# A quantised feed-forward stage rewritten: steps of four row tiles, scale arithmetic on four columns, relu and square on ScalarE, codes transposed in fp32

**Trace summary.** One profiled execution on the slowest core, in us unless ns is written; L12 is line 12 of the kernel. 1 busy time (PEld: TensorE's weight loads), 2 busy tenths in 40 slices (PEclk: granted clock), 3 DMA queues, 4 the chain that ended last, 5 costly groups with the idle time before them and its releaser, 6 DMA issues. The chain is left out here.

```text
span 4603.5 us, 87631 instructions
## 1 busy us (share of the span) xinstructions
PE 4004.7 (87%) x29003; PEld 2732.5 (59%) x29034; DVE 2843.5 (62%) x6892; ACT 2020.1 (44%) x3627; POOL 992.5 (22%) x1840
## 2 busy tenths in 40 slices
PE   5999999554555999999979999999989999999999
PEld 3555555233333555555545555555568888888888
DVE  5666666699996777777755666666643333333333
ACT  2555555355553555545544555555432222222222
POOL 3444344000001223323223444444310000000000
PEclk8999999766666999999988999999999999999999
DMA  2000000000000000000000000000020000000000
GB/s 92 12 11 11 9 11 8 24 0 0 0 0 15 10 9 9 11 9 9 7 9 10 19 18 18 15 17 18 24 81 28 15 27 14 27 14 27 14 28 14
DMA packets 79347, 80.23 MB, mean 17 GB/s; under 512 B 4880, under 2 KB 76560, under 8 KB 79248
## 3 DMA queue, kind: packets, MB, share of 16 engines
q1 hardware_dynamic: 79248, 78.91, 5.5%
HBM read 53.73 MB, written 25.17 MB: 17 GB/s over the span
## 5 line engine op out<-in xcount | busy, mean ns | idle before, releaser
L621 DVE TENSOR_REDUCE a_neg_max<-psum 128x2 f32<-128x512 f32 x512 | 329.3, 686 | 187.9 <-PE psum L791 186.6
L1293 DVE TENSOR_REDUCE d_neg_max<-psum 128x2 f32<-128x256 f32 (+1 forms) x512 | 261.5, 553 | 279.6 <-PE psum L1456 277.5
L621 DVE TENSOR_REDUCE c_neg_max<-psum 128x2 f32<-128x512 f32 x512 | 329.0, 685 | 137.5 <-PE psum L791 136.6
L521 ACT ACTIVATE c_exps<-psum 128x512 f32<-128x512 f32 x512 | 277.9, 595 | 246.9 <-PE psum L813 246.9
L521 ACT ACTIVATE a_exps<-psum 128x512 f32<-128x512 f32 x512 | 277.9, 595 | 206.1 <-PE psum L813 205.8
L1196 ACT ACTIVATE d_exps<-psum 128x512 f32<-128x512 f32 (+1 forms) x512 | 223.2, 488 | 284.2 <-PE psum L1483 284.1
L2312 PE MATMUL psum<-e_hidden_l,e_e_l_high 128*128 128x512 f32 x1024 | 321.0, 395 | 0.0
L791 PE MATMUL psum<-c_k_by_parity,c_q_high_low 32*128 32x512 f32 x1536 | 289.5, 445 | 5.2 <-DVE c_neg_max L621 5.2
L810 PE MATMUL psum<-a_q_by_parity,a_k_stationary 32*128 32x512 f32 x1536 | 270.7, 432 | 23.2 <-ACT a_exps L521 22.5
L791 PE MATMUL psum<-a_k_by_parity,a_q_high_low 32*128 32x512 f32 x1536 | 266.1, 435 | 10.1 <-DVE a_neg_max L621 10.0
L810 PE MATMUL psum<-c_q_by_parity,c_k_stationary 32*128 32x512 f32 x1536 | 265.3, 440 | 3.6 <-ACT c_exps L521 2.8
(11 more groups left out here) (375 smaller groups left out, 10336.5 us busy)
## 6 DMA issues: line engine op xcount, KB each, us to landing
x_all<-in_x_dram SPq DMA_DIRECT2D x4, 2048.0 KB, 15.8
a_ctx<-in_ctx_t_dram SPq DMA_DIRECT2D x32, 256.0 KB, 2.7
c_ctx<-in_ctx_t_dram SPq DMA_DIRECT2D x32, 256.0 KB, 2.7
x_rows<-d_x SPq DMA_DIRECT2D x32, 256.0 KB, 2.2
out_dram<-d_y SPq DMA_DIRECT2D x32, 256.0 KB, 2.3
e_x<-x_rows SPq DMA_DIRECT2D x16, 512.0 KB, 4.3
e_y<-out_dram SPq DMA_DIRECT2D x16, 512.0 KB, 3.9
out_dram<-e_y SPq DMA_DIRECT2D x16, 512.0 KB, 3.2
```

The costliest lines, as they stand in the source:

```text
L521: s_.activation(EX[:, t], st_bank[t % 3], ACT.Exp).then_inc(exp_done, 1)
L621: v.tensor_reduce(NM[:, :, t, r, m], sc_bank[u % 3].rearrange("p (e k) -> p e k", e=2), AX.X, ALU.max, negate=True).then_inc(sc_used, 1)
L1293: v.tensor_reduce(NM[:, :, t, r, m], sc_bank[u % 3][:, 0:512 if t else 256].rearrange("p (e k) -> p e k", e=2), AX.X, ALU.max, negate=True ...
```

**Old kernel.**

- median of three runs: 4608.29 us (4605.59 to 4613.78)
- the profiled execution: 4605.38 us, span 4603.5 us
- PE / DVE / ACT / POOL busy over the span: 87% / 62% / 44% / 22%
- `bit_ffn` in that span: from 853.7 us to 1433.9 us

**Computes.**

```python
def bitlinear(x, norm_w, w):
    x_norm = rmsnorm(x, norm_w)
    x_q = x_norm + jax.lax.stop_gradient(activation_quant(x_norm) - x_norm)   # 127 / max|x|, round, / scale
    w_q = w + jax.lax.stop_gradient(weight_quant(w) - w)                      # round(w / mean|w|) in -1, 0, 1
    return jnp.einsum('bsd,hd->bsh', x_q, w_q)
h = bitlinear(x, norm1_w, w1)                                 # 256 -> 1024
h = act_scale * jnp.square(jax.nn.relu(h)) + act_bias
y = bitlinear(h, norm2_w, w2)                                 # 1024 -> 256
```

**Modification.** The pipeline's unit becomes a quad, four tiles: `step(p, n)` for p = -1 to 16, in the step of quad p the front of quad p+2 and the middle of quad p on DVE, the transposes and first products of quad p+1 and the second ones of quad p-1 on PE, and on ACT what belongs to those. The row statistics and scales of a quad are 128x4 tiles, so one small operation serves four tiles; each is followed by a wait for its own end (`m_link`, `f_link`). The first normalisation is one operation, (x - mean) * n1; 1/rms goes into the scale. relu's square goes from DVE to ACT as `Square`: act_scale's root is folded into the row's scale, its sign into n2 and the bias. The codes stay as RND + code in fp32 until after the transposes: PE transposes fp32 (`ident_f` in place of `ident_b`), and the ACT copy out of PSUM takes RND off and makes bf16; `QB`, `Q2B` and their operations go. The second codes' PSUM buffer `T2` has two banks (fp32), still one buffer; `YB` has two halves of one bank, and an update of x waits for both halves of a pair. SP loads n1 first and n2 last; the first quad's codes are made before the weights.

```diff
+        K = 4
+        NQ = NT // K
...
-            TB = PS[:, 0, 0:P].bitcast(BF16)
+            TB = PS[:, 0, :]
-            T2B = PS[:, 5, :].bitcast(BF16)
-            YB = PS[:, 6, 0:D]
+            T2 = PS[:, 5:7, :].rearrange("p k f -> p (k f)")
+            YB = [PS[:, 7, n * D:(n + 1) * D] for n in range(2)]
...
                 # ACT
+                def codes2(q, k):
+                    t = 4 * q + k
                     act.wait_ge(q2t_ready, t + 1)
+                    if known(t, 2):
+                        act.wait_ge(y_ready, t - 1)
+                    s_.activation(Q2T[:, k % 2].rearrange("p c q -> p (c q)"), T2, ACT.Identity, bias=MINUS_RND[:]).then_inc(q2t_evac, 1)
...
+                def squares(u, n, k):
...
+                    s_.activation(R[:, k % 2].rearrange("p (k f) -> p k f", k=2), HB[k % 2], ACT.Relu, scale=C1[:, n, k:k + 1]).then_inc(r_ready, 1)
+                    act.wait_ge(r_ready, t + 1)
...
+                    s_.activation(G[:, n, k], R[:, k % 2], ACT.Square).then_inc(g_ready, 1)
...
+                    s_.activation(SQ[:], G[:, n, k], ACT.Square, bias=BIAS[:], accum_out=MSQ[:, n, k:k + 1]).then_inc(sq_ready, 1)
+
+                def step(p, n):
+                    if there(p, 1):
+                        codes(p + 1, 0)
+                        codes(p + 1, 1)
+                    if there(p, 0):
+                        root(p)
+                    if there(p, -1):
+                        codes2(p - 1, 0)
+                        codes2(p - 1, 1)
+                    if there(p, 1):
+                        squares(p + 1, 1 - n, 0)
...
                 # DVE
+                def mean_square(p, n):
+                    dve.wait_ge(sq_ready, 4 * p + 4)
...
+                def y_update(q, n, k):
+                    t = 4 * q + k
+                    dve.wait_ge(y_ready, t + 2 - k % 2)
                     xs = self.X[:, sl(t, 1), :].rearrange("p o d -> p (o d)")
+                    v.scalar_tensor_tensor(xs, YB[k % 2], C2[:, n, k:k + 1], xs, ALU.mult, ALU.add).then_inc(y_used, 1)
...
-                        v.scalar_tensor_tensor(G[:, 1 - n], R[:, 1 - n], AB[:, 0:1], R[:, 1 - n], ALU.mult, ALU.mult).then_inc(g_ready, 1)
...
                 # PE
+                def codes2(q, k):
+                    t = 4 * q + k
                     pe.wait_ge(q2_ready, t + 1)
                     if known(t, 1):
                         pe.wait_ge(q2t_evac, t)
                     for cc in range(KH2):
-                        i = tr(T2B[:, cc * P:(cc + 1) * P], Q2B[:, cc * P:(cc + 1) * P], self.IDB[:])
+                        i = tr(T2[:, cc * P:(cc + 1) * P], Q2[:, k, cc * P:(cc + 1) * P], self.IDF[:])
                     i.then_inc(q2t_ready, 1)
```

More of the change, by code:

```diff
@@ L1699, in middle @@
-                def middle(t):
-                    act.wait_ge(q2f_ready, t + 1)
-                    if known(t, 1):
-                        act.wait_ge(q2t_ready, t)
-                    s_.activation(Q2B[:], Q2[:], ACT.Identity, bias=MINUS_RND[:]).then_inc(q2_ready, 1)
-                def step(t, n):
-                    if there(t, 1):
-                        relu(t + 1, 1 - n)
-                    if there(t, 0):
-                        root(t)
-                    if there(t, -1):
-                        last(t - 1)
-                    if there(t, 2):
-                        front(t + 2)
-                    if there(t, 0):
-                        middle(t)
-                    if there(t, 1):
-                        squares(t + 1, 1 - n)
+                    s_.activation(R[:, k % 2].rearrange("p (k f) -> p k f", k=2), HB[k % 2], ACT.Relu, scale=C1[:, n, k:k + 1]).then_inc(r_ready, 1)
@@ new lines, in _ @@
+                dve.wait_ge(act_in, 16)
+                for k in range(K):
+                    centred(0, k)
+                for k in range(K):
+                    centred_max(0, k)
+                for k in range(1, 5):
+                    front(0, k)
+                for k in range(K):
+                    quantise(0, k)
+                dve.wait_ge(w_in, 16 * 5)
+                v.tensor_reduce(WS[:], WF[:, 0, :], AX.X, ALU.add, apply_absolute_value=True).then_inc(sums, 1)
+                v.tensor_scalar(ROOT[:, 0:1], AB[:, 0:1], -1.0, None, ALU.mult).then_inc(act_abs, 1)
@@ new lines, in step @@
+                def step(p, n):
+                    mid, fr, up, u = there(p, 0), there(p, 2), there(p, -1), p + 2
+                    if mid:
+                        mean_square(p, n)
+                    for k in range(K):
+                        if mid:
+                            y2(p, n, k)
+                            y2_max(p, k)
+                        if up and k == 2:
+                            y_update(p - 1, 1 - n, 0)
+                            y_update(p - 1, 1 - n, 1)
+                        if up and k == 3:
+                            y_stats(p - 1, 0)
+                            y_stats(p - 1, 1)
+                    for k in range(K):
+                        if mid:
+                            middle(p, n, 2 * k + 1)
+                        if fr:
+                            centred(u, k)
+                        if mid:
+                            middle(p, n, 2 * k + 2)
+                        if fr:
+                            centred_max(u, k)
+                    if mid:
+                        middle(p, n, 9)
+                    if up:
+                        y_update(p - 1, 1 - n, 2)
+                        y_update(p - 1, 1 - n, 3)
+                    if mid:
+                        middle(p, n, 10)
+                    if up:
+                        y_stats(p - 1, 2)
+                    for k in range(K):
+                        if mid:
+                            second(p, k)
+                        if fr:
+                            front(u, k + 1)
+                    if fr:
+                        scale1(u, n)
```

364 lines of the change are left out of this document (203 added, 161 removed).

**Estimate beforehand.** DVE's own list bounds the stage; a quad falls from 33.8 us to 23.0 plus a 3.0 wait, 26.0, which with the edges saves 114.6 us of the profiled 4605.38, giving 4492 us, range 4460 to 4548.

**Effect.** Run time went down by 2.3%.

The changed kernel takes **4505.1 us** (median of four runs, 4498.8 to 4506.3) against 4610.0 for the kernel before in the runs beside it: a ratio of 0.977, 95% interval 0.9753 to 0.9787. The forecast was 4492, the range 4460 to 4548. The profiled execution took 4504.2 us (span 4502.3), 101.2 less than that of before. The stage itself, from the start of L190 to the end of the last statistics, went from 1433.48 + 0.43 - 861.08 = 572.8 us to 470.5; by the forecast it was 1319.3 - 861.08 = 458.2.

The account below looks back on a forecast made before the run.

Parts of the forecast that it names:

- The forecast's own: DVE's update waits 2 to 5 us for the second product, 25 to 28 us a quad, 4479 to 4518; chance 0.60.
- Rival 1: PE's clock stays high: DVE's wait is 0.8 us, a quad 23.8, total 4462 to 4465; chance 0.13.
- Rival 2: PE's clock stays low through the step's head: wait 7.1 us, a quad 30.1, total 4546; chance 0.22.
- rival 3: PE and ACT take turns on single PSUM buffers: a quad 41.5 us, 87 us slower, 4692; chance 0.03.
- rival 4: ACT is the bound: a square costing three times its row makes 34.6 us a quad, about 4600; chance 0.02.
- the prediction's rules: On DVE, dependent operations start 0.03 us after the previous end, independent ones 0.085 before it; 0.008 us shortfall per operation.
- 18 of them hold the next one back for 0.12: In DVE's list of 48 operations a quad, four maxima and 14 linked operations delay the next, 2.2 us together.
- Thirteen full steps: The stage's 13 full steps at 26.0 us a quad, 23.0 of DVE's list plus 3.0 of wait: 338 us.
- The first step on DVE: The stage's first DVE step starts at 905.5 and, without updates, takes 20.1 us.
- the step without a front: A step near the stage's end, bounded by ACT: 24.3 us.
- last step and drain: At the stage's end, the last step with a middle takes 18.9 us, the last quad's drain 12.5.
- 4490.8 and 2.9: Profiled 4605.38 less 114.6 us gives 4490.8; the median of the runs is 2.9 higher; forecast 4492.

Follow-up runs that it names:

- Run 1: The change with the first two updates of x later, behind the first small operations of the second norm's chain, their statistics one link further; 4479.0 us, 0.9708 of before.
- run 2: The change with the waits of the chain's first nine linked small operations put directly ahead of the next chain operation; 4481.1 us, 0.9711 of before.
- run 6: The change with each of a step's 14 linked small operations done as four one-column operations, one wait behind the fourth; 4551.5 us, 0.9859 of before.
- run 5: The change with relu's square back on DVE as a product, four a step; 4656.0 us, 1.0095 of before.
- run 3: The change with 32 extra unused 128x512 products on PE at the end of each step; 4494.2 us, 0.9737 of before.
- run 8: As run 7, with 24 extra unused 128x512 products on PE at the end of each step; 4448.7 us, 0.9651 of before.
- run 7: The change with the edits of run 1 and run 2, and the second pair of updates moved behind the codes; 4453.4 us, 0.965 of before.
- run 4: The change with 60 extra unused fp32 transposes on PE at the end of each step; 4515.5 us, 0.9797 of before.
- run 9: As run 8, with 47 extra unused fp32 transposes in place of its 24 extra products; 4433.3 us, 0.9609 of before.
- run 11: The kernel of run 8 again, with more rounds; 4444.9 us, 0.962 of before.
- run 10: The kernel of run 7 again, with more rounds; 4456.1 us, 0.966 of before.
- run 12: As run 11, with 47 extra 128x256 products in place of 24 of 128x512; 4444.5 us, 0.963 of before.

**Why the prediction was right, and where its numbers were off.**

**Which case.** The forecast's own: the waits view has the update on the second product, 3.4 us where 3.0 was said, and the clock falls and rises once a step. DVE reaches that wait 7.5 us into the step (7.4 was said) and leaves it after 10.8 (10.4). Rival 1 needs the head at 1.00; it is at 0.50. Rival 2 needs it low up to the product; it rose at 6.4 us. Rivals 3 and 4 need DVE to wait for ACT's sums; it doesn't: ACT ends 23.8 us after the step's start (1279.44 - 1255.62; 24 was said), 3.5 before it is needed. Run 1 shows that the wait adds to the step whole.

**The step, 27.3 for 26.0.** By the prediction's rules the chain with the front's operations is 9 x 0.18 + 4 x (0.478 + 0.420) - 17 x 0.085 + 9 x 0.12 + 17 x 0.008 = 4.98 us. It measured 6.10 in the loop and 4.68 ahead of it. The term that was mis-sized is "18 of them hold the next one back for 0.12": it is 0.12 ahead of the loop (0.03 behind the end in place of 0.085 before it), but about twice that in the loop, where register operations follow the wait (run 2). With the measured 0.156 and 0.483, the chain without any hold would be 3.71; run 2, without holds, took 3.73. The rows of before didn't show it: there each wait stands directly ahead of the operation that needs it, as the order of before has it. 12 x (6.10 - 4.98) = 13.4 us of the stage. The other two parts of the list came to 11.39 and 6.46; by the same rules (13 operations and four holds; 18 and five) they are 11.47 and 6.47. The wait was 0.34 longer, 4.4 us over 13 steps.

**The full steps and the edges.** Thirteen full steps took 353.0 us for 338: 25.2 for the one ahead of the loop, 27.3 for the twelve in it. The first step on DVE came 44.1 us after L190 began (44.4), took 19.5 (20.1); the step without a front 23.9 (24.3); last step and drain 30.1 (31.4). Together 470.5 for 458.2: the edges, each a little shorter than forecast, hid 2.6 of the full steps' 15.0.

```profile
866.34 0.22 DVE L190 TENSOR_TENSOR rrms<-rrms,rstd 128x64 f32<-128x64 f32 x1
...
910.40 0.17 DVE L1846 TENSOR_SCALAR b_s<-b_sum_sq 128x4 f32<-128x4 f32 x1 [13.02 <-ACT b_sq L1711]
...
1336.14 0.74 DVE L1891 BATCH_NORM_STATS2 row_stats<-x_all 128x6 f32<-128x256 f32 x2
```

So the stage saved 102.3 us for 114.6; in this profile the first piece ended 5.3 us later than before and those behind the stage took 4 less, which leaves 101.2.

**Slips in the working that changed little.** 4490.8 and 2.9 are 4493.7, not 4492. The 34.6 us of rival 4 come from three times DVE's square; three times ACT's own row would give 24 + 4 x 2 x 1.15 = 33.2. And the earlier trace rows are not all of DVE's waits in that stretch: it also waited once for ACT's root, for 0.3 us.

**The parts.** Four columns for one were worth 3.3 us a step (run 6). The square on ACT, with the order that goes with it, was worth 10.1 against the places chosen in run 5, of which 4.5 are the operation: the prediction had priced the operation alone and left out that DVE's square also parts ACT's list in two. The clock's price is real, as the rivals had it: the wait falls from 3.4 to 1.2 to 1.3 us in the steps whose head stays at the upper level (run 3; rival 1 had said 0.8), and the step by 1.1 where ACT's end bounds it (run 8 against run 7). What the codes kept in fp32 and the one normalising operation are worth was not measured apart.

**What to carry to other kernels.**

In a hardware loop, put a wait directly ahead of the instruction that needs it and not behind the one that signals: the instructions between them, and their register work, then run under the operation (here 2.4 us of a step of 27, of which 1.4 are the register work). An operation that waits for another engine belongs as late in an in-order list as its result allows; when it has moved, look at the next such operation, which was covered only because the first one waited. Read a gain of one stage from that stage's own length, since later pieces of the same program can change though nobody edited them.

**What the hardware showed that was not expected.**

- A wait behind an operation costs more in a loop than outside: 0.16 to 0.29 us of idle time each, against 0.03 for the same instructions with constants.
- PE held at 1.00 through 6.7 us of fp32 transposes (run 4). Behind 2.2 us of idle time ahead of a step it was at the lower level each time (run 4), behind 1.9 us it fell to it in six of eleven steps (run 3), and with under 0.9 us (runs 8 and 9) it stayed up.
- Stops of up to 2.6 us with no releaser but issue: on DVE where a longer loop returns (run 6), and on PE in the unedited last piece, four and six times in runs 8 and 11, twice in runs 1 and 2, once in run 4, not in the change nor in runs 3, 7, 9, 10 and 12. DVE stops there too, five times some 2 us in runs 2, 7, 9, 10 and 12, whose last piece is only 2 to 4 us longer than in the change.
